# Feed-forward phase: transpose of the normalised tokens moved from TensorE to VectorE blocks and 16 DMA transfers, from batch 2 on

**Profile.** How to read it: one execution, slowest core, us unless ns; L and a number is a source line. 1 busy time by engine, 2 the same in 40 slices (tenths; PEclk the granted TensorE clock), 3 DMA queues, 4 the chain that set the end, 5 groups by cost and what they waited for, 6 DMA issues and landing times. The chain is left out here.

```text
span 973.5 us, 20498 instructions
## 1 busy us (share of the span) xinstructions
PE 910.6 (94%) x7205; PEld 694.7 (71%) x7205; DVE 689.3 (71%) x1880; ACT 642.2 (66%) x1683; POOL 374.5 (38%) x680
## 2 busy tenths in 40 slices
PE   5999999998999999999899999997798999999998
PEld 5777776776776777677677767775576777787776
DVE  5667677878768777777886787777847766677654
ACT  5567766666765777676677666765546776776765
POOL 1234544466445556445655455654501001110000
PEclk9999999999999999999999999998999999999999
DMA  8233584485466469457646844784853555674544
GB/s 292 73 101 78 145 214 120 121 205 141 132 161 167 131 149 227 126 120 168 163 128 146 209 120 129 159 235 129 175 175 85 158 106 135 120 173 106 107 97 124
DMA packets 86826, 142.43 MB, mean 146 GB/s; under 512 B 22466, under 2 KB 31170, under 8 KB 86596
## 3 DMA queue, kind: packets, MB, share of 16 engines
q1 hardware_dynamic: 60868, 92.86, 34.1%
q0 software_dynamic: 25856, 48.27, 23.1%
HBM read 65.55 MB, written 16.78 MB: 85 GB/s over the span
## 5 line engine op out<-in xcount | busy, mean ns | idle before, releaser
L523 POOL DMA_DIRECT2D turned<-halfway x544 | 268.1, 503 | 100.3 <-DVE halfway L720 82.4
L729 DVE CUSTOM_DVE_ANT_0 score_ps<-score_ps,causal_add 128x128 f32<-128x128 f32 (+3 forms) x512 | 232.4, 521 | 55.1 <-PE score_ps L981 54.3
L591 ACT ACTIVATE probs_wide<-score_ps,shift 128x512 f32<-128x512 f32 (+1 forms) x256 | 160.4, 646 | 77.7 <-DVE shift L729 77.7
L591 ACT ACTIVATE probs_last<-score_ps,shift 128x256 f32<-128x256 f32 (+1 forms) x256 | 104.5, 430 | 55.4 <-DVE shift L729 55.4
L720 DVE STREAM_TRANSPOSE halfway<-probs_wide 128x512 f32<-128x512 f32 (+1 forms) x256 | 140.1, 604 | 0.2 <-ACT probs_wide L591 0.2
L1282 DVE TENSOR_TENSOR hT<-gelu,hT 128x512 fp32r<-128x512 f32 x128 | 88.0, 690 | 69.9 <-ACT hT L1269 69.8
L1262 ACT ACTIVATE gelu<-psf,b1c 128x512 f32<-128x512 f32 x128 | 88.3, 690 | 48.8 <-PE psf L1403 45.1
L981 PE MATMUL score_ps<-k,q 32*128 32x512 f32 (+3 forms) x1024 | 96.6, 469 | 25.5 <-ACT probs_wide L591 18.0
L1412 PE MATMUL psf<-hT,wkT 128*128 128x512 f32 x384 | 108.6, 399 | 2.3 <-DVE hT L1282 1.8
L1403 PE MATMUL psf<-pT,wqT 128*128 128x512 f32 x384 | 109.4, 401 | 0.0
L892 PE MATMUL ring<-xnT,wqT 128*128 128x512 f32 x384 | 104.0, 407 | 0.0
(11 more groups left out here) (127 smaller groups left out, 1474.3 us busy)
## 6 DMA issues: line engine op xcount, KB each, us to landing
turned<-halfway POOLq DMA_DIRECT2D x288, 64.0 KB, 2.4
turned<-halfway SPq DMA_DIRECT2D x224, 64.0 KB, 2.7
turned<-halfway SPq DMA_DIRECT2D x256, 48.0 KB, 2.4
turned<-halfway POOLq DMA_DIRECT2D x256, 48.0 KB, 2.1
xbuf<-in_x_dram SPq DMA_DIRECT2D x8, 1024.0 KB, 6.4
vc<-in_ctx_dram SPq DMA_DIRECT2D x8, 1024.0 KB, 8.3
xres<-x_scratch SPq DMA_DIRECT2D x8, 1024.0 KB, 8.7
xres<-in_x_dram POOLq DMA_DIRECT2D x8, 1024.0 KB, 12.2
```

The lines of the kernel that those rows point to most:

```text
L523: pool.dma_start(arrived(u, i, j), turned_block(u, i, j)).then_inc(exchanged_pool[u], 16)
L591: done = nc.scalar.activation(probs[u][:, h, c0:c1], score_ps[:, h, c0:c1], ACT.Exp, scale=-1.0, bias=shift[:, par, h, i:i + 1], accum_out ...
L729: done = nc.vector.tensor_tensor_reduce(out=score_ps[:, h, c0:c1], in0=score_ps[:, h, c0:c1], in1=causal_add[:, S - (c1 - c0):S], scale=1. ...
```

**Old kernel.**

- time, median of 3 runs: 974.07 us (973.41 to 974.23)
- profiled execution: its own time: 975.31 us
- profiled execution: span: 973.5 us
- mean granted clock of TensorE: 0.993 of full speed
- TensorE matmul busy: 910.6 us (94%)
- VectorE busy: 689.3 us (71%)
- ScalarE busy: 642.2 us (66%)
- GpSimd busy: 374.5 us (38%)

**Task.**

```python
x = x + attention(layernorm(x), ctx, ctx, ...)
# feed-forward: D=512, rank 128, F=2048
P = einsum('bsd,dr->bsr', layernorm(x), U1)
H = gelu_tanh(einsum('bsr,rf->bsf', P, V1) + b1)
Q = einsum('bsf,fr->bsr', H, U2)
x = x + einsum('bsr,rd->bsd', Q, V2) + b2
```

**Patch.** For batches 2 to 7 VectorE transposes the 32x32 blocks of each normalised token tile right after it is normalised (rounds 12 to 15, two steps ahead). Sixteen DMA transfers of 64 KB, eight issued by SyncE and eight by GpSimd, then exchange the blocks between the partition groups, back into the buffer of the normalised tokens. ScalarE and VectorE make the two halves from SBUF instead of PSUM. TensorE transposes only batches 0 and 1. In the table the turn of batches 3 to 7 (now the making of the halves) moves from round 3 to round 5, and batch 2 gets the places of the others.

```diff
--- before.py
+++ after.py
@@ -1114,6 +1114,11 @@
         y = sb("y", [P, NT, D])
         result = kept.xres
         xnT = sb("xn2T", [P, 2, NK, S], F32R)
+
+
+        TURNED = 2
+        halfway = sb("halfway_f", [P, Q, NT, NK, P // Q])
+        arrived = xn[:, :, :].rearrange("p t d -> p (t d)").rearrange("p (i t k c) -> p i t k c", i=Q, t=NT, k=NK)
         pT = sb("pT", [P, 2, 2, S], F32R)
         qT = sb("qT", [P, 2, S], F32R)
         gelu = sb("gelu", [P, RING, S])
@@ -1143,20 +1148,30 @@
         var_done = sem("f_var_done")
         rstd_done = sem("f_rstd_done")
         normed = sem("f_normed")
+        blocked = sem("f_blocked")
+        exchanged = sem("f_exchanged")
+        exchanged_pool = sem("f_exchanged_pool")
+        turned_split = sem("f_turned_split")
         y_set = sem("y_set")
         y_ready = sem("y_ready")
         stored = sem("stored")
 
 
+        PAIRS = [(i, (i + d) % Q) for d in range(Q) for i in (0, 2, 1, 3)]
+        BY_POOL = 8
+
+
 
         FIRST = [("x", t) for t in range(NT)] + ["p"]
-        STEP = [("x", t) for t in range(NT)] + ["p"] + [("o", t) for t in range(NT)]
         LAST = [("o", t) for t in range(NT)]
+        STEP = ["p"] + LAST
 
         def use(j, key):
             if j is None:
                 return FIRST.index(key)
-            return len(FIRST) + j * len(STEP) + (LAST if j == B - 1 else STEP).index(key)
+            if j == 0:
+                return len(FIRST) + (FIRST + LAST).index(key)
+            return 2 * len(FIRST) + len(LAST) + (j - 1) * len(STEP) + (LAST if j == B - 1 else STEP).index(key)
 
         def bank(j, key):
             return gen_ps[use(j, key) % GENS]
@@ -1167,8 +1182,9 @@
 
 
 
-        PREPARED = {1: ((0, 1), (0, 6), (0, 8), (0, 13)), 2: ((0, 10), (1, 0), (1, 4), (1, 9))}
-        PREPARED.update({b: ((b - 2, 7), (b - 2, 12), (b - 1, 3), (b - 1, 9)) for b in range(3, B)})
+
+        PREPARED = {1: ((0, 1), (0, 6), (0, 8), (0, 13))}
+        PREPARED.update({b: ((b - 2, 7), (b - 2, 12), (b - 1, 5), (b - 1, 9)) for b in range(TURNED, B)})
         STATS, NORM, TURN, PRODUCT = range(4)
 
         def beside(what, j, m):
@@ -1183,6 +1199,14 @@
 
             return PREPARED[b][PRODUCT][1] + NK
 
+
+        def block_turned(i, j):
+
+            return halfway[i * (P // Q):(i + 1) * (P // Q), j, :, :, :].rearrange("p t k c -> p (t k c)")
+
+        def block_arrived(i, j):
+
+            return arrived[j * (P // Q):(j + 1) * (P // Q), i, :, :, :].rearrange("p t k c -> p (t k c)")
 
         block = ctx.enter_context(nc.Block())
 
@@ -1197,6 +1221,11 @@
                     sp.wait_ge(evacuated, use(j, ("o", t)) + 1)
                     sp.dma_start(out[j:j + 1, t * P:(t + 1) * P, :].rearrange("a p d -> (a p) d"),
                                  result[:, t, :]).then_inc(stored, 16)
+
+            def exchange(b):
+                sp.wait_ge(blocked, (b - TURNED + 1) * NT)
+                for i, j in PAIRS[:-BY_POOL]:
+                    sp.dma_start(block_arrived(i, j), block_turned(i, j)).then_inc(exchanged, 16)
 
             def set_bias():
 
@@ -1212,6 +1241,8 @@
                     if j + 2 == B - 1:
                         sp.wait_ge(kept.x1_stored, 16 * NT * B)
                     load(j + 2)
+                if j + 1 < B:
+                    exchange(j + 1)
                 store(j - 1)
                 set_bias()
             store(B - 1)
@@ -1227,7 +1258,14 @@
                 pool.wait_ge(var_done, b)
                 pool.tensor_tensor(rstd[:, :], varp[:, :], minus_half[:, :], ALU.pow).then_inc(rstd_done, 1)
 
+            def exchange(b):
+                pool.wait_ge(blocked, (b - TURNED + 1) * NT)
+                for i, j in PAIRS[-BY_POOL:]:
+                    pool.dma_start(block_arrived(i, j), block_turned(i, j)).then_inc(exchanged_pool, 16)
+
             for j in range(B):
+                if TURNED <= j + 1 < B:
+                    exchange(j + 1)
                 pool.wait_ge(y_set, (j + 1) * 16)
                 if j == B - 1:
                     pool.wait_ge(kept.x1_stored, 16 * NT * B)
@@ -1243,6 +1281,12 @@
                 act.wait_ge(gen_ready, use(j, ("x", t)) + 1)
                 nc.scalar.activation(xnT[:, 0, :, t * P:(t + 1) * P],
                                      bank(j, ("x", t))[:, :].rearrange("p (k t) -> p k t", k=NK), ACT.Copy).then_inc(rounded, 1)
+
+            def turned_hi(b, t):
+                act.wait_ge(exchanged, (b - TURNED + 1) * 16 * (len(PAIRS) - BY_POOL))
+                act.wait_ge(exchanged_pool, (b - TURNED + 1) * 16 * BY_POOL)
+                nc.scalar.activation(xnT[:, 0, :, t * P:(t + 1) * P].rearrange("p k (i c) -> p k i c", i=Q),
+                                     arrived[:, :, t, :, :].rearrange("p i k c -> p k i c"), ACT.Copy).then_inc(rounded, 1)
 
             def p_hi(j):
                 act.wait_ge(gen_ready, use(j, "p") + 1)
@@ -1268,7 +1312,10 @@
                             act.wait_ge(h_used, tiles + n + 1 - RING)
                         nc.scalar.activation(hT[:, n % RING, 0, :], gelu[:, n % RING, :], ACT.Copy).then_inc(h_rounded, 1)
                     for b, t in beside(TURN, j, m - 1):
-                        tile_hi(j, t)
+                        if b < TURNED:
+                            tile_hi(j, t)
+                        else:
+                            turned_hi(b, t)
                     if not last and m == made_by(j + 1):
                         p_hi(j)
                 if not last and made_by(j + 1) > NF:
@@ -1286,6 +1333,17 @@
                 cols = slice(t * P, (t + 1) * P)
                 minus(xnT[:, 1, :, cols], bank(j, ("x", t))[:, :].rearrange("p (k t) -> p k t", k=NK),
                       xnT[:, 0, :, cols]).then_inc(evacuated, 1)
+
+            def turned_lo(b, t):
+                dve.wait_ge(rounded, splits(b - 1, t) + 1)
+                minus(xnT[:, 1, :, t * P:(t + 1) * P].rearrange("p k (i c) -> p k i c", i=Q),
+                      arrived[:, :, t, :, :].rearrange("p i k c -> p k i c"),
+                      xnT[:, 0, :, t * P:(t + 1) * P].rearrange("p k (i c) -> p k i c", i=Q)).then_inc(turned_split, 1)
+
+            def turn_blocks(b, t):
+                dve.wait_ge(normed, (b - 1) * NT + t + 1)
+                nc.vector.transpose(halfway[:, :, t, :, :].rearrange("p j k c -> p k j c"),
+                                    xn[:, t, :].rearrange("p (k j c) -> p k j c", j=Q, c=P // Q)).then_inc(blocked, 1)
 
             def p_lo(j):
                 buf = 0 if j is None else (j + 1) % 2
@@ -1302,8 +1360,8 @@
 
             def normalise(b, t):
                 dve.wait_ge(rstd_done, b)
-                if b > 1:
-                    dve.wait_ge(gen_ready, use(b - 2, ("x", t)) + 1)
+                if b == TURNED:
+                    dve.wait_ge(gen_ready, use(0, ("x", NT - 1)) + 1)
                 nc.vector.tensor_scalar(xn[:, t, :], tokens[b % 2][:, t, :], mv[:, t, 0:1], rstd[:, t:t + 1],
                                         ALU.subtract, ALU.mult).then_inc(normed, 1)
 
@@ -1332,8 +1390,13 @@
                         norm_stats(b, t)
                     for b, t in beside(NORM, j, m):
                         normalise(b, t)
+                        if b >= TURNED:
+                            turn_blocks(b, t)
                     for b, t in beside(TURN, j, m):
-                        tile_lo(j, t)
+                        if b < TURNED:
+                            tile_lo(j, t)
+                        else:
+                            turned_lo(b, t)
                     if not last and m == made_by(j + 1):
                         p_lo(j)
                 if not last and made_by(j + 1) >= NF:
@@ -1370,7 +1433,10 @@
                     claim(j, "p")
                     if j is None:
                         idle(14)
-                    pe.wait_ge(evacuated, use(j, ("x", NT - 1)) + 1)
+                    if j is None or j + 1 < TURNED:
+                        pe.wait_ge(evacuated, use(j, ("x", NT - 1)) + 1)
+                    else:
+                        pe.wait_ge(turned_split, (j + 2 - TURNED) * NT)
                 ps = bank(j, "p")
                 for i, i2 in TERMS:
                     done = nc.tensor.matmul(ps[:, :], u1[:, i, k, :], xnT[:, i2, k, :], start=(k == 0 and (i, i2) == TERMS[0]),
@@ -1413,7 +1479,8 @@
                                                     start=(n == 0 and i == 0), stop=(n == NF - 1 and i == 2))
                         done.then_inc(h_used, 1)
                     for b, t in beside(TURN, j, m):
-                        tile(j, t)
+                        if b < TURNED:
+                            tile(j, t)
                     for b, k in beside(PRODUCT, j, m):
                         first_product(j, k)
             outputs(B - 1)
```

**Predicted.** TensorE was taken to bound the feed-forward rounds (1.40 us each), VectorE the end of every step. 974.1 + 9.0 (step's end) + 9.4 (late product, 10.6 saving included) gave about 992.5 us, 979 to 1003 in 8 cases of 10.

**Effect.** The edit cost 3.1% of the run time.

The changed kernel takes 1004.48 us (median of 4 runs, 1001.43 to 1006.41) against 973.74 us before: a ratio of 1.0314, 95% interval 1.0287 to 1.0340. The profiled execution has a span of 999.6 us and a mean granted clock of 0.984 against 0.993.

The account below looks back on a forecast made before the run.

Parts of the forecast that it names:

- The saving of the transposes: Feed-forward, TensorE: four transposes of 0.44 us fewer in each of six steps, 1.76 us a step, 10.6 us in all.
- The late product: Product with U1 waits for the last token half: 1.7 us later in five steps, 0.9 in the sixth, 9.4 us net.
- The step's end: Three block transposes ahead of the last hT in VectorE's queue: hT about 1.8 us later in five steps, 9 us.
- The transfers: Between block transposes and halves: they have some 8 us and should stay hidden.
- TensorE's speed after a wait: Feed-forward rounds on TensorE: taken at 1.40 us each.

**Why the forecast had the direction and missed the size.**

The forecast was 992.5 us (979 to 1003) and the kernel took 1004.48 us: slower, as forecast, but by 30.7 us instead of 18.4. The main cause of the outcome is that the product with U1 waits for token halves that are made too late, and that TensorE's clock falls in that wait. Of the six steps that prepare a batch in the new way, five have a wait of 3.44 us and one a wait of 2.67 us. With the halves put back from round 5 to round 3 alone the kernel took 975.93 us, 28.6 us less.

- **The saving of the transposes: held in the total, not in a step.** The forecast took four transposes of 0.44 us in each of six steps off TensorE, 10.6 us. A kernel without block transposes and transfers, in which TensorE does not transpose these batches and the halves stand in round 3, took 963.25 us against 973.90, 10.65 us less. A full step of it took 29.58 us instead of 30.8, so 1.2 us was saved and not 1.76: the product now waits 0.26 us for the last half and its first three matmuls take 0.93 us instead of 0.70. Something else was saved: the kernel before waited 1.2 us for the halves of batch 2, and in the new places of that batch it does not. By the two profiles the whole feed-forward phase, from its first product matmul to the end of the span, is 8.5 us shorter (719.2 to 973.5 us before, 717.5 to 963.3 us in this kernel). That 10.65 meets 10.6 so closely is partly chance.

- **The late product: held in its time, its price somewhat too high.** The forecast counted the rounds of ScalarE (gelu, rounded copy and a token half need about 1.6 us, TensorE's round 1.40 us) and VectorE's statistics in rounds 7 and 8, and got the product 1.7 us later in a step than before. The trace of the changed kernel has it 18.51 us after the first matmul of the last Q product instead of 16.78, which is 1.73 us. In its chain VectorE's queue runs hT (the second half of a tile of H), statistics and token half without a gap right up to the product, and the product waits for a piece of work of 0.6 us that stands last in a full queue. In the sum the lateness costs 20.0 us: 9.4 us, and the 10.6 us of saving that it swallows. Two kernels that differ in the round of the halves, with the wait of the later one filled so that the clock stays up, took 992.13 and 975.93 us: 16.2 us.

- **The step's end: held in kind, its cost too small.** The forecast put three block transposes ahead of the last hT: 1.8 us in five steps, 9 us. The block transposes alone, added to the kernel before, cost 10.9 us: 1.6 us a step from the work itself, 8.0 us, and 2.9 us from a lower granted clock in two steps, in which nine matmuls took 3.45 and 3.63 us instead of 2.10. In the changed kernel they cost a little more: with the halves in round 3 it is 2.2 us above its kernel before (975.93 against 973.70), and without block transposes and transfers 10.65 us below, 12.9 us apart, each of the two being uncertain by nearly 2 us. This price again includes a fall of the clock, at one step's end in the profile.

- **The transfers: held.** The forecast had them hidden, and the changed kernel without them took 1004.9 us, which is not distinguishable from 1004.48. They stay hidden even with the halves in round 3: there the product comes 15.33 us after the first matmul of the last Q product, with the transfers and without them.

- **The step that failed: TensorE's speed after a wait.** The sum gave TensorE 1.40 us a round whatever came before, and so priced each wait at its length alone. The traces show that TensorE did 0.08 us of work in the 3.5 us ahead of the product, that the granted clock of the next 5.3 us was 0.68 in the mean, and that three matmuls took 1.28 us instead of 0.70. That is 1.54 us in this step; the clock fell in the same way behind all five waits of 3.44 us, but not behind the one of 2.67 us, and it fell once at the end of a step. Filling the product's wait with 26 plain transposes, with the halves as late as ever, brought the kernel to 992.13 us, and in its profile the clock fell behind no wait of these steps: the clock after the waits costs 12.4 us, the fall at the step's end included. The Trainium skill's page "TensorE: Matmul & The Clock Gate" tells of this in its section "HAM oscillation — how this bites in real kernels": a wait inside a loop makes the array restart at half rate in every iteration. This case's trace agrees for five of the six waits, with 1.28 us against 0.70 us for three matmuls. Its section "Wait — 56ns, not 53.3ns?" gives 426.7 ns between matmuls of 512 columns at the lower clock; 1.28 us over three is 427 ns, so the trace agrees there too.

Without the clock the time is the forecast's 992.5 us within 0.4 us, and part of that is luck: the forecast had 9.0 us for the step's end and 20.0 us for the late product, where 12.9 and 16.2 us were measured, and these two errors cancel.

The account of the 30.7 us, from medians: 10.65 us saved with the transposes; 12.9 us paid at the step's end; 16.2 us for the late product at full clock; 12.4 us for the clock behind the waits. That adds up to 30.9 us, the same but for the noise of the medians. With the halves in round 3 the kernel is 0.2% slower than before (1.0006 to 1.0041): what TensorE saves, 1.2 us in a full step, VectorE's three block transposes at the end of the step more than take back (there a step took 31.23 us against 29.58 without them, 1.65 us). Whether the change gains with the halves in round 3 and the block transposes away from the step's end was not run.

Executions of the changed kernel differ by up to 5 us, and the mean granted clock goes with it (0.984 in the execution of 1001.43 us, 0.980 in those of 1006.33 and 1006.41 us). Part of such a difference is how often the clock falls at a step's end: once in the execution of 1001.43 us, and in all five steps that can show it in an execution of 1009.45 us of the kernel without transfers, whose waits are the same. Why it falls there in one execution and not in another stays open.

**What to carry to other kernels.**

Taking work off an engine that is 94% busy, as TensorE here, pays only if the engines that feed it can keep the faster pace at each place where it waits for all of something: lay out their queues round by round, and count the time from the last piece that must be ready. A wait of TensorE can cost more than its length, as the five of 3.44 us did here; look at the matmul durations and the granted clock of the stretch behind it, and add that to the sum (here 12.4 us in all). When a sum comes out near the measured time, check its terms one by one: here two of them were off by almost 4 us each, in opposite directions. When work is moved to another engine, ask what stands behind it in that engine's queue at the end of a step, where there is least lead.

**What the runs showed of the hardware.**

- The granted clock fell after each of five waits of TensorE of 3.44 us (0.68 in the mean of the 5.3 us behind one of them) and stayed at 1.00 after one of 2.67 us. With block transposes alone added to the kernel before, it also fell in two steps out of five at the end of a step in which TensorE was never idle for more than 1.3 us at a time but did, in the one of the two looked at, only 0.97 us of work in 2.8 us (0.55 in the stretch behind it). Three matmuls of 512 columns took 1.28 us at the lower level and 0.70 us at the full one.
- Twenty-six transposes of 128x128 fp32, 3.00 us together, kept the granted clock at 1.00 through and after the wait. The Trainium skill's page "TensorE: Matmul & The Clock Gate", section "Part 4: PE-mode transpose", says that transposes don't count as work for the clock in the same way as matmuls; in this run they kept it up, and the measurement decides here.
- A 32x32 block transpose of 128x512 fp32 on VectorE took 712 ns. It waits for the normalisation right ahead of it on the same engine, and the changed kernel's timeline shows what that costs. The normalisation, which needs nothing of its forerunner, starts at 892.50 us, 0.08 us before that one has ended (891.89 + 0.69); the block transpose starts at 893.08 us, 0.04 us after the normalisation has ended (892.50 + 0.54).
